# Two 3x3 convolutions moved to 64x32 TensorE tiles on slabs of four image rows, with wider copies of the input

### Which function is being tuned?

```python
x = x + _L0_conv_ref(_gn(x), w_experts, bias, fc_w, fc_b)   # 3x3, 16->16 channels, reflect padding;
                                                            # kernel of a sample = softmax mix of 3 experts
x = x + _L1_conv_ref(_gn(x), weight)                        # 3x3 depthwise on abs(), zero padding
x = x + _L2_conv_ref(_gn(x), 8)                             # 17x17 box mean
x = x + _L3_conv_ref(_gn(x), w1, w2, w3, w4, w5)            # sum of 8 neighbours, then an MLP:

h = elu(einsum('bchw,oc->bohw', xn, w1))                    # 128 -> 64 (each channel repeated 8 times)
h = elu(w2 h); h = elu(w3 h); h = elu(w4 h)                 # 64 -> 64
F_int = w5 h                                                # 64 -> 64, mean over 4, times 0.1
```

### What does the change do?

Both 3x3 convolutions get their input in `win0` and `win1`, two tensors of 128 partitions each for slabs of four output rows: each 64-partition half holds four image rows (input rows for two output rows), and every row of `y` is copied by DMA into them, 14 and 12 DMAs a sample where 12 and 6 copied the halo. A pair of chunks is then 24 matmuls of 64 partitions x 32 output columns (three taps, four column groups, two row halves) in place of two times four matmuls over the full array; the pairs stand in two slots of a quarter. The tap matrices shrink from 3 x 128 columns to 3 x 32. The neighbour sums of step 3 go from VectorE to GpSimd, `y3` shares the memory of `y1` (with waits for its last readers), the first sample's copies are issued on two queues, and the load of the second sample is issued right behind the first sample's. The third group-sum matmul is dropped; GpSimd multiplies by -1 in its place.

```diff
-HALO = 6 * C
+WIN = 2 * R * C // 4
+ORDER = (0, 2, 1, 3)
...
+    row = np.arange(P) // C % 4
+    o, oc = np.divmod(np.arange(2 * C), C)
...
+             ("tap_mask", np.stack([np.arange(2)[None, :] == row[:, None] - kh for kh in range(3)], 1)),
...
+        late.append((f"tap{kh}", (c[:, None] == oc[None, :]) & (row[:, None] == o[None, :] + kh)))
...
-        y3 = sb("y3", [P, K, W + 2])
-        halo0 = sb("halo0", [HALO, K, W])
-        halo1 = sb("halo1", [HALO, K, W])
+        y3 = y1
+        win0 = [sb(f"win0_{n}", [P, K, W + 2]) for n in range(2)]
+        win1 = [sb(f"win1_{n}", [P, K, W + 2]) for n in range(2)]
...
-        t0 = sb("t0", [P, 3, P])
-        tpart = sb("tpart", [P, 3, 3, P])
-        th0 = sb("th0", [HALO, P])
+        t0 = sb("t0", [P, 3, 2 * C])
+        tpart = sb("tpart", [P, 2, 3, 2 * C])
...
-        HALO0 = 12 * 16
-        HALO1 = 6 * 16
+        MIX = 3
+        SPREAD = 5
+        WIN0 = 14 * 16
+        WIN1 = 12 * 16
...
+        PAIR_AT = ((0, 2), (1, 3))
+        EVAC_AT = (((0,), (2,), (1,), (3,)), ((), (0,), (2,), (1, 3)), ((0,), (1,), (2,), (3,)), ((0,), (1,), (2,), (3,)))
...
             for kh in range(3):
-                for kw in range(3):
-                    ins = eng.tensor_tensor(
-                        tpart[:, kh, kw, :].rearrange("p (r o) -> p r o", o=C),
-                        mixed[:, kh, kw, :].unsqueeze(1).to_broadcast([P, R, C]),
-                        mask[:, kh, :].unsqueeze(2).to_broadcast([P, R, C]), ALU.mult)
-                ins.then_inc(spread_step, 1)
-            eng.tensor_tensor(th0[:, :].rearrange("p (r o) -> p r o", o=C),
-                               whmix[:, 0, :].unsqueeze(1).to_broadcast([HALO, R, C]),
-                               const("halo_mask", HALO).unsqueeze(2).to_broadcast([HALO, R, C]), ALU.mult).then_inc(spread_step, 1)
-            eng.wait_ge(spread_step, i * SPREAD + 3)
-            eng.tensor_tensor(t0[:, :, :], tpart[:, 0, :, :], tpart[:, 1, :, :], ALU.add).then_inc(spread_step, 1)
-            eng.wait_ge(spread_step, i * SPREAD + 5)
-            eng.tensor_tensor(t0[:, :, :], t0[:, :, :], tpart[:, 2, :, :], ALU.add).then_inc(spread_step, 1)
+                part = tpart[:, kh - 1, :, :] if kh else t0[:, :, :]
+                eng.tensor_tensor(
+                    part.rearrange("p b (r o) -> p b r o", o=C),
+                    mixed[:, kh, :, :].unsqueeze(2).to_broadcast([P, 3, 2, C]),
+                    mask[:, kh, :].unsqueeze(1).unsqueeze(3).to_broadcast([P, 3, 2, C]), ALU.mult).then_inc(spread_step, 1)
+            eng.wait_ge(spread_step, i * SPREAD + 2)
+            eng.tensor_tensor(t0[:, :, :], t0[:, :, :], tpart[:, 0, :, :], ALU.add).then_inc(spread_step, 1)
+            eng.wait_ge(spread_step, i * SPREAD + 4)
+            eng.tensor_tensor(t0[:, :, :], t0[:, :, :], tpart[:, 1, :, :], ALU.add).then_inc(spread_step, 1)
+
+        def around(y, win, h, last):
+
+            a, b = h * WIN, WIN - h * WIN
+            lo, hi = h * K // 2, (h + 1) * K // 2
+            first, end = max(lo, 1), min(hi, K - 1)
+            if last:
+                return [(win[1][b + 3 * C:b + 4 * C, lo:end], y[0:C, lo + 1:end + 1])]
+            return [(win[0][b:b + WIN, lo:hi], y[C:5 * C, lo:hi]),
+                    (win[1][a:a + WIN, lo:hi], y[3 * C:7 * C, lo:hi]),
+                    (win[0][a + C:a + WIN, lo:hi], y[0:3 * C, lo:hi]),
+                    (win[0][a:a + C, first:hi], y[7 * C:P, first - 1:hi - 1]),
+                    (win[1][b:b + 3 * C, lo:hi], y[5 * C:P, lo:hi])]
+
+        def windows0(eng, i, halves):
+
+            eng.wait_ge(y0_written, 3 * i + 3)
+            for h in halves:
+                for dst, rows in around(y0, win0, h, False) + around(y0, win0, h, True):
+                    eng.dma_start(dst, rows).then_inc(win0_in, 16)
+                dst, rows = ((win0[1][3 * C:4 * C, K - 1:K], y0[6 * C:7 * C, K - 1:K]) if h else
+                             (win0[0][0:C, 0:1], y0[C:2 * C, 0:1]))
+                eng.dma_start(dst, rows).then_inc(win0_in, 16)
...
-            def halos0(i):
-
-                sp.wait_ge(y0_written, 3 * i + 3)
-                for kw in range(3):
-                    a, b = kw * 2 * C, (kw * 2 + 1) * C
-                    for dst, rows in ((halo0[a:a + C, 1:K], y0[(R - 1) * C:P, 0:K - 1, kw:kw + W]),
-                                      (halo0[a:a + C, 0:1], y0[C:2 * C, 0:1, kw:kw + W]),
-                                      (halo0[b:b + C, 0:K - 1], y0[0:C, 1:K, kw:kw + W]),
-                                      (halo0[b:b + C, K - 1:K], y0[(R - 2) * C:(R - 1) * C, K - 1:K, kw:kw + W])):
-                        sp.dma_start(dst, rows).then_inc(halo0_in, 16)
-
-            def halos1(i):
-
-                sp.wait_ge(y1_written, 2 * i + 2)
-                for kw in range(3):
-                    a, b = kw * 2 * C, (kw * 2 + 1) * C
-                    for dst, rows in ((halo1[a:a + C, 1:K], y1[(R - 1) * C:P, 0:K - 1, kw:kw + W]),
-                                      (halo1[b:b + C, 0:K - 1], y1[0:C, 1:K, kw:kw + W])):
-                        sp.dma_start(dst, rows).then_inc(halo1_in, 16)
+            def windows1(i):
+
+                for h in range(2):
+                    sp.wait_ge(y1_written, 2 * i + h + 1)
+                    for dst, rows in around(y1, win1, h, False):
+                        sp.dma_start(dst, rows).then_inc(win1_in, 16)
+                for h in range(2):
+                    for dst, rows in around(y1, win1, h, True):
+                        sp.dma_start(dst, rows).then_inc(win1_in, 16)
...
-                    halos1(t + 1)
+                    windows1(t + 1)
                 if mlp:
                     stack_rests(t - 1, 3)
                 if more:
-                    halos0(t + 2)
+                    windows0(sp, t + 2, range(2))
...
-            halos0(0)
-            sp.wait_ge(zeroed, 3)
             sp.wait_ge(x_loaded, LOAD)
             load(1)
+            windows0(sp, 0, (0,))
+            sp.wait_ge(zeroed, 4)
...
-                pool.tensor_tensor(st[k][:, 1:2], gs[k][:, 2:3], st[k][:, 0:1], ALU.mult).then_inc(norm_step[k], 1)
+                pool.nop(nofuse=True)
+                pool.tensor_scalar(st[k][:, 1:2], gs[k][:, 0:1], st[k][:, 0:1], -1.0, ALU.mult, ALU.mult).then_inc(norm_step[k], 1)
...
+            def near_sums(i, c):
+
+                if c == 0:
+                    pool.wait_ge(y3_written, i + 1)
+                if c >= 2:
+                    pool.wait_ge(near_low, Q * i + c - 1)
+                y = blocks(y3, c)
+                pool.tensor_tensor(near_sum[:, c % 2], y[:, :, 0:W], y[:, :, 1:W + 1], ALU.add).then_inc(near_pairs_done, 1)
+                pool.wait_ge(near_pairs_done, Q * i + c + 1)
+                pool.tensor_tensor(near_sum[:, c % 2], near_sum[:, c % 2], y[:, :, 2:W + 2], ALU.add).then_inc(near_rows, 1)
...
-                    for c in range(Q):
-                        lower_near(t, c)
+                    near_sums(t, 0)
+                    near_sums(t, 1)
+                    lower_near(t, 0)
+                    near_sums(t, 2)
+                    lower_near(t, 1)
+                    near_sums(t, 3)
+                    lower_near(t, 2)
+                    lower_near(t, 3)
...
+                if not (isinstance(i, int) and i < 2):
+                    act.wait_ge(conv_evac[3], Q * (i - 1))
...
+            windows0(act, 0, (1,))
...
-                pe.matmul(psm[:, 0:2], const("group"), ms[k][:, :], start=True, stop=True)
-                last = pe.matmul(psm[:, 2:3], const("neg_group"), ms[k][:, 0:1], start=True, stop=True)
+                last = pe.matmul(psm[:, 0:2], const("group"), ms[k][:, :], start=True, stop=True)
...
-                if k == 0:
-                    if j == 0:
-                        pe.wait_ge(y0_written, 3 * i + 3)
-                        pe.wait_ge(spread_step, SPREAD * i + SPREAD)
-                    for kw in range(3):
-                        pe.matmul(o, t0[:, kw, :], blocks(y0, j)[:, :, kw:kw + W], start=kw == 0, stop=False)
-                    if j == 0:
-                        pe.wait_ge(halo0_in, HALO0 * i + HALO0)
-                    last = pe.matmul(o, th0[:, :], blocks(halo0, j), start=False, stop=True)
-                elif k == 1:
-                    if j == 0:
-                        if isinstance(i, int) and i == 0:
-                            pe.wait_ge(setup_dve, SETUP_DVE)
-                        pe.wait_ge(y1_written, 2 * i + 2)
-                    for kw in range(3):
-                        pe.matmul(o, t1[:, kw, :], blocks(y1, j)[:, :, kw:kw + W], start=kw == 0, stop=False)
-                    if j == 0:
-                        pe.wait_ge(halo1_in, HALO1 * i + HALO1)
-                    last = pe.matmul(o, th1[:, :], blocks(halo1, j), start=False, stop=True)
-                elif k == 2:
+                if k == 2:
...
+            def conv_pair(i, k, n, last_conv):
+
+                if n:
```

(143 more changed lines are left out.)

8 lines of the change are left out of this document (removed).

### Where does the old version spend its time?

One profiled execution on the slowest core, in us unless ns is written; L12 is line 12 of the kernel. 1 busy time (PEld: TensorE's weight loads), 2 busy tenths in 40 slices (PEclk: granted clock), 3 DMA queues, 4 the chain that ended last, 5 costly groups with the idle time before them and its releaser, 6 DMA issues.

```text
span 946.8 us, 9275 instructions
## 1 busy us (share of the span) xinstructions
PE 821.2 (87%) x2377; PEld 396.0 (42%) x2377; DVE 741.6 (78%) x1264; ACT 597.4 (63%) x1105; POOL 226.9 (24%) x296
## 2 busy tenths in 40 slices
PE   1658786888999899998999899989999898979993
PEld 1423433343444445453545344444545353524331
DVE  2644674857989788988989798988888689877994
ACT  0020212566777768686777768686869477978883
POOL 2030234111522115121512142121511122131000
PEclk9988887989999999999999999999999999999997
DMA  5425432514120320205020311123020202001201
GB/s 98 78 38 90 85 50 61 95 27 68 14 54 25 59 41 17 61 17 81 11 66 11 65 22 43 34 48 50 17 62 19 46 18 61 17 17 33 63 17 44
DMA packets 68751, 43.18 MB, mean 46 GB/s; under 512 B 5602, under 2 KB 62306, under 8 KB 68722
## 3 DMA queue, kind: packets, MB, share of 16 engines
q1 hardware_dynamic: 66976, 42.57, 23.6%
q10 hardware_dynamic: 1746, 0.27, 0.3%
HBM read 9.67 MB, written 8.39 MB: 19 GB/s over the span
## 4 chain that ended last, share of the span: by engine, by line
PE 40%; DVE 25%; ACT 11%; DMA 10%; issue 5%; SPq 5%; POOL 2%; DVEq 0%; ACTq 0%; POOLq 0%
PE pz L696 21%; PE pc L640 7%; DVE g L891 6%; DMA xs<-in_x_dram 5%; ACT u L582 4%; DMA halo<-y 4%; DVE bn L812 3%; SPq L392 3%; ACT u L574 3%; PE pc L665 3%; DVE box_sum L928 3%; PE pc L655 3%; DVE u L887 3%; DVE box_sum L943 2%; PE pc L668 2%
## 5 line engine op out<-in xcount | busy, mean ns | idle before, releaser
L574 ACT ACTIVATE u<-pz 128x512 f32<-128x512 f32 x472 | 277.9, 595 | 180.8 <-PE pz L696 141.2
L696 PE MATMUL pz<-g,wT 128*128 128x512 f32 x768 | 363.3, 613 | 8.8 <-DVE g L891 8.2
L891 DVE SCALAR_TENSOR_TENSOR g<-u,pz 128x512 f32<-128x512 f32 x476 | 308.3, 682 | 72.8 <-ACT u L582 69.4
L582 ACT ACTIVATE u<-u 128x512 f32<-128x512 f32 x472 | 286.5, 635 | 1.3
L696 PEld LDWEIGHTS pz<-g,wT 128*128 128x128 f32 x768 | 145.7, 195 | 199.2 <-issue 127.1
L812 DVE BATCH_NORM_STATS2 bn<-xs 128x6 f32 (+1 forms) x128 | 87.1, 688 | 29.9 <-DMA xs<-in_x_dram 20.0
L655 PE MATMUL pc<-y,t 128*128 128x512 f32 x192 | 93.0, 622 | 8.0 <-DVE t L362 8.0
L665 PE MATMUL pc<-y,t 128*128 128x512 f32 x192 | 93.5, 625 | 2.4 <-ACT y L548 2.4
L692 PE MATMUL pz<-stack,w1T 128*128 128x512 f32 x256 | 80.4, 443 | 14.3 <-DMA stack<-near_rest 11.2
L459 POOL TENSOR_TENSOR st<-nv,con 128x1 f32<-128x1 f32 x32 | 17.9, 559 | 262.2 <-DVE nv L832 262.2
L471 POOL TENSOR_TENSOR near_part<-box_sum,near_part 128x512 fp32r<-128x512 f32 x32 | 40.9, 1288 | 148.5 <-ACT near_part L563 148.5
(11 more groups left out here) (108 smaller groups left out, 730.4 us busy)
## 6 DMA issues: line engine op xcount, KB each, us to landing
halo<-y SPq DMA_DIRECT2D x96, 120.0 KB, 3.3
xs<-in_x_dram SPq DMA_DIRECT2D x8, 1024.0 KB
stack<-near_rest SPq DMA_DIRECT2D x64, 128.0 KB, 2.3
out_dram<-xs SPq DMA_DIRECT2D x8, 1024.0 KB
stack<-stack SPq DMA_DIRECT2D x32, 128.0 KB, 2.2
halo<-y SPq DMA_DIRECT2D x48, 8.0 KB, 2.7
g<-in_con_late_dram SPq DMA_DIRECT2D x1, 712.0 KB, 10.2
con<-in_con_early_dram SPq DMA_DIRECT2D x1, 272.5 KB, 15.5
```

The costliest lines, as they stand in the source:

```text
L574: act.activation(u[:, m, :], pz[:, m, :], ACT.Relu, scale=-1.0, bias=0.0).then_inc(relu_done, 1)
L582: act.activation(u[:, m, :], u[:, m, :], ACT.Exp, scale=-1.0).then_inc(exp_done, 1)
L696: pe.matmul(pz[:, m, :], wT[:, l - 1, :], g[:, m, :], start=True, stop=True).then_inc(z_mm, 1)
L891: dve.scalar_tensor_tensor(out=elus(j, q, l)[:, m, :], in0=u[:, m, :], scalar=-1.0, in1=pz[:, m, :], op0=ALU.add, op1=ALU.max).then_inc(g_ ...
```

### How fast was the old version?

| | before |
|---|---|
| median of 3 runs | 951.59 us (950.04 to 955.53) |
| profiled execution | 948.61 us, span 946.8 us |
| busy: PE, DVE, ACT, POOL | 821.2 (87%), 741.6 (78%), 597.4 (63%), 226.9 (24%) us |
| granted TensorE clock, mean | 0.955 of full speed |
| DMA | 43.18 MB, 23.6% of 16 engines' span on the main queue |
| chain that ended last | PE 40%, DVE 25%, ACT 11%, DMA 10%, issue 5%, SPq 5%, POOL 2% |
| ELU on ACT, L574 and L582 | x472 each, mean 595 and 635 ns |
| ELU join on DVE, L891 | x476, mean 682 ns |
| statistics on DVE, L812 | x128, mean 688 ns |
| evacuation of convolution 0, L871 | 742 ns (by instruction, from 400 to 700 us) |
| PE's wait for halo DMAs, L668 | 27.8 us in all |
| `y1` complete (L548) before the halo of convolution 1 | 527.64 us |
| ACT beside the ELU in quarter 2 | L539 to L543 2.57 us; four copies like L556, 0.64 us each |

### Did it help?

Run time went down by 4.8%.

The changed kernel took 905.91 us (median of 4 runs, 903.43 to 912.2), beside 952.92 us for the kernel before on the same chip: ratio 0.9517, 95% interval 0.946 to 0.9574. It is 47 us faster; the forecast was 66 us (886 us, range 862 to 918). The profiled executions differ by 45.2 us (span 946.8 and 901.6 us).

The account below looks back on a forecast made before the run. The prediction took TensorE to set the loop's pace, with VectorE limiting quarter 0 and ScalarE quarter 2 after the change. Six bodies give 51 us and the filling 15, sum 66 us: 886 us, range 862 to 918.

Parts of the forecast that it names:

- The eight tiles overlap, so a pair of chunks takes 2.7 to 3 us: Convolutions: if row halves overlap like column groups, a pair is three products deep, about 2.7 to 3 us instead of 6.9.
- Quarter 2 shrinks by 7.5 us and ScalarE is its limit at about 25 us: Quarter 2, 32.9 us before: VectorE loses 7.1 us of sums; ScalarE's ELU, normalising and rounding limit it at about 25.
- Quarter 0 gains 1 us, because VectorE is as long there as TensorE: Quarter 0, 27.7 us before: TensorE's convolution gets 8 us shorter, but VectorE has as much work, so 1 us is counted.
- The prediction's terms for VectorE: Quarter 0: 16 joins 10.9 us, 8 statistics 5.5, four scans 7.4, four evacuations 3.0, small work about 2.
- Quarters 1 and 3 do not change: Loop body: the forecast counts gains in quarters 0 and 2 only, with no term for quarters 1 and 3.
- The filling of the pipeline gets 15 us shorter: Bodies -1 and 0: shorter products, smaller spread, earlier second load, less about 5 us for slower GpSimd sums: 15 us.
- The early second load: Pipeline filling: an earlier load of the second sample, one part of the 15 us gain, given no size of its own.
- In the loop the copies do not stall TensorE for long: Loop: 4 KB rows, first half issued early and a pair one slot later make long waits for 2.1 MB of windows unlikely.
- The slower outcome of about 975 us: Quarter 2: windows at the halo's rate take 24 us, TensorE stands some 12 us each; chance of slower 0.10.
- 51 were forecast for six bodies: Loop: quarter 0's 1 us and quarter 2's 7.5 us, over six full bodies, give 51 us.

### Why the prediction came out as it did

The kernel became 47 us faster (ratio 0.9517), because in quarter 2 of the loop body, where convolution 1 runs beside the MLP, two engines were near the limit (TensorE busy 29.5 and VectorE 27.7 of 32.9 us) and the change took work from both. Over five bodies this quarter fell from 167.1 to 115.7 us. First the quarter before the change, then after it:

```profile
525.76:558.68 32.92, 29.49 (x78) 12.83 (x76) 27.69 (x47) 22.74 (x43) 6.04 (x7) 0.95 0.36 58
```

```profile
504.65:527.79 23.14, 20.34 (x140) 7.53 (x138) 19.31 (x34) 21.13 (x41) 11.34 (x12) 1.00 0.62 135
```

(Start and end, length, then busy time of TensorE, its weight loads, VectorE, ScalarE and GpSimd, and the granted clock.) Neither part does it alone: with the neighbour sums moved to GpSimd and no tiles the kernel took 940.4 us, with the tiles and the sums left on VectorE 938.4 us, with both 905.9, beside 951 to 953 us before. The parts alone give about 10 and 12 us, together 47. With the tiles alone VectorE became the busiest engine of the quarter (24.5 of 27.6 us) and TensorE stood 3.1 us for a join; with the move alone TensorE stayed busy for 29.4 of 32.9 us.

Point by point:

- *The eight tiles overlap, so a pair of chunks takes 2.7 to 3 us.* Right: 2.81 us for 48 instructions, where two full-array chunks took 6.87 us. That column groups overlap stood in the trace of before (four products of 32 columns in 1.06 us); that the two row halves do as well was assumed there, and the 2.81 us show it. The Trainium skill says the same of the tiles (TensorEngine Tiling, "Key Properties"): different tiles can load weights and multiply in parallel. This case's trace agrees.
- *Quarter 2 shrinks by 7.5 us and ScalarE is its limit at about 25 us.* The direction was right, the term too small: the quarter shrank by 10.3 us, to 23.1. ScalarE was the busiest there, but with 21.1 us of the 23.1. The 25 us were added up from the mean durations of single instructions, and these overlap: two activations of 0.59 and 0.64 us start 0.48 and 0.52 us apart. Also only two of the four roundings fell in this quarter. No run shortened ScalarE's work, so that it sets the length of the quarter now is not shown.
- *Quarter 0 gains 1 us, because VectorE is as long there as TensorE.* Quarter 0 fell by 3.1 us, but that is an early departure and not a gain. TensorE leaves it sooner, waits 3.1 us for the statistics at the start of quarter 1, and quarter 1 grew by 4.4 us. Taken together the two quarters even lost 1.3 us a body (242.7 us before, 249.2 after, in five). The prediction's terms for VectorE add up to 28.8 us, more than the 27.7 of the quarter; the trace of before has it busy for 25.3 of 27.8 us, at least in part because neighbouring instructions overlap here too (four joins in a row take 2.47 us, not four times 0.68). That VectorE holds quarter 0 was still right: TensorE waits 2.4 us there for an evacuation between its two pairs, and with a quarter of the columns in eight statistics the quarter fell by another 2.5 us.
- *Quarters 1 and 3 do not change* (the sum holds no term for them). This step failed. They gave back 4.4 and 2.2 us a body. Before, the last slot of a convolution's quarter held a chunk of 3.4 us on TensorE, and behind it VectorE finished its row of work (scan, last evacuation, statistics, merging: 4.9 us from the last join) while TensorE was still busy. Now quarter 0 has no convolution product in its last slot, and quarter 2 evacuates two chunks there, so that row stands open: TensorE's waits for it were 0.77 and 0.88 us before, and are 3.1 and 2.5 us now. Moving only the box scan behind the merging, with no work left out, cut the wait from 3.1 to 1.6 us and the two quarters by 2.2 us a body (kernel 900.8 us). That is half of what quarter 1 gave back; for quarter 3 the same cause is argued from the rows, and no run tested it. A second cost hangs on the wait: behind it TensorE ran products of 4.3 to 5.3 us that take 3.6 otherwise, in four of five quarters 1 and three of five quarters 3. The granted clock of the stretch from 579.80 to 605.80 us was 0.87, where quarter 2 ran at 1.00, so part of the stretch ran at the lower of the two levels (1.2 and 2.4 GHz).

```profile
579.80:605.80 26.00, 22.88 (x73) 12.64 (x75) 20.48 (x40) 18.81 (x36) 5.28 (x8) 0.87 0.24 53
```

  By the Trainium skill (TensorE: Matmul & The Clock Gate, "Part 1: The HAM clock gate") an idle TensorE is put on half rate. The rows agree in part: these slow products stand behind waits of 2.5 and 3.1 us, but in two of the five quarters 3 and one of the five quarters 1 a wait of the same length is followed by products of 3.6 us. In quarter 3 the granted clock is then 1.00 and the quarter 1.7 us shorter.
- *The filling of the pipeline gets 15 us shorter.* This step failed, and it is the larger part of the 19 us that are missing: the first full quarter 2 began at 215.2 us, and before at 215.7. The products were shorter, but the first convolutions had nothing to do meanwhile, and had to wait until all of their 2.1 MB of copies had landed: 12.4, 14.6 and 6.4 us ahead of three of them. Before, three of four products of a chunk needed no copy, so the wait of 4.6 us for the halo stood behind work. With a quarter of the bytes these waits fell by 15.3 us, the MLP began at 141.9 us and not at 155.5, and the kernel took 891.5 us. TensorE also idled more and ran slower: pairs took 4.1 to 5.4 us in this stretch, and the granted clock of the first 155 us was 0.79, where it was 0.89 before. The early second load is a part of the forecast that may have come: with the old order of loads and one queue the kernel took 913.2 us, some 7 us more, but the traces do not show these 7 us apart from what the filling differs by anyway. Before and after:

```profile
0.00:155.00 155.00, 97.36 (x261) 52.23 (x261) 82.07 (x203) 19.15 (x28) 37.55 (x70) 0.89 0.41 69
```

```profile
0.00:155.00 155.00, 65.19 (x477) 30.16 (x477) 70.59 (x176) 19.16 (x28) 36.32 (x63) 0.79 0.57 112
```

- *In the loop the copies do not stall TensorE for long.* Right: 1.2 us a body, where the halo cost 3.15; with a quarter of the bytes five bodies took 480.0 us and not 480.2. The slower outcome of about 975 us, with 12 us of waiting in each quarter 2, did not happen. The prediction gave longer rows, the early issue of half of the copies and a later slot as reasons against it; which of them did it no run shows.

In sum: 0.5 us gained in the filling where 15 were forecast; 34.0 us gained in five bodies and 10.7 behind them, together 44.7, where 51 were forecast for six bodies. Two errors met in these 51: quarter 2 gave more than its term, and quarters 0, 1 and 3 together gave less than nothing, so that the sum came near is partly luck. Open: the filling differs between kernels whose start is the same code (the MLP began at 155.5, 161.5 and 162.1 us in three of them), so single microseconds of it are not to be read from one trace. Most of that difference is one wait: the third of the waits for windows was 6.4 us in the first of them, and 11.3 and 11.7 us in the others. Measured on those, the filling became 6 us longer than before and not 0.5 us shorter.

### What carries over to other kernels?

When two engines share a stage almost evenly, price a change to one by the other engine's busy time in that stage, and look for the pair of moves: here 10 and 12 us alone were 47 us together. When an in-order engine gets shorter, ask what other engines did behind its last instruction, because that row of work becomes a wait at the next hand-over; and while a pipeline fills, a copy that all products need is paid in full, whatever the loop hides.

### What did the runs show of the hardware?

Eight tiles of 64x32 ran as one: 48 instructions of 512 columns in 2.81 us at a granted clock of 1.00, with 587 ns for the shortest of them and 589 ns for the median. The time from one DMA issue to the next on the same queue was shorter with fewer bytes: the first sample's seven window DMAs took 9.6 us (25.44 to 35.09) behind a 1 MB load, the same seven with a quarter of the bytes, also behind the load, 4.7 us (24.71 to 29.40).

```profile
25.44 7.64 SPq L370 DMA_DIRECT2D win<-y  x6
33.12 1.97 SPq L373 DMA_DIRECT2D win<-y  x1
```

```profile
24.71 4.03 SPq L371 DMA_DIRECT2D win<-y  x6
28.78 0.62 SPq L374 DMA_DIRECT2D win<-y  x1
```
